# A gated slot-attention layer with a Hadamard feed-forward on eight cores: an earlier clip in the prefix stage, and a last block rooted by GpSimd and stored in two halves

## What was changed

Two parts that do not touch each other.

1. In the prefix stage VectorE clips the scores of visit i + 1 right after the low part of visit i. Before, it did so after the running sum, the low parts of packs and the butterflies of visit i.
2. For the last block GpSimd computes variance + epsilon and raises it to the power -0.5, in place of nine small VectorE instructions. VectorE then norms the block in two halves of 256 columns; the first half is stored by ScalarE's queue, the second by SyncE's.

```diff
--- before.py
+++ after.py
@@ -362,8 +362,8 @@
         gate_done, up_done, f_tanh_ready, f_act_ready, hid_ready, h_hi_ready, h_lo_ready = (
             sem(n) for n in ("gate_done", "up_done", "f_tanh_ready", "f_act_ready", "hid_ready", "h_hi_ready",
                              "h_lo_ready"))
-        y_done, y_added, ln2_stat, ln2_mv, ln2_step, shift_ready, normed2, last_normed, out_stored = (
-            sem(n) for n in ("y_done", "y_added", "ln2_stat", "ln2_mv", "ln2_step", "shift_ready",
+        last_var, last_rooted, y_done, y_added, ln2_stat, ln2_mv, ln2_step, shift_ready, normed2, last_normed, out_stored = (
+            sem(n) for n in ("last_var", "last_rooted", "y_done", "y_added", "ln2_stat", "ln2_mv", "ln2_step", "shift_ready",
                              "normed2", "last_normed", "out_stored"))
 
         def source(name):
@@ -466,13 +466,12 @@
                     sp.wait_ge(w2_stored, 16 * W2_SLICES)
                     sp.dma_start(rows[:, :, :], x_tok).then_inc(rows_in, 16)
 
-            for c in range(NC):
-                if c < NC - 1:
-                    sp.wait_ge(normed2, c + 1)
-                else:
-                    sp.wait_ge(last_normed, 1)
+            for c in range(NC - 1):
+                sp.wait_ge(normed2, c + 1)
                 sp.dma_start(out[:, c, :], rows[:, c, :]).then_inc(out_stored, 16)
-            sp.wait_ge(out_stored, 16 * NC)
+            sp.wait_ge(last_normed, 2)
+            sp.dma_start(out[:, NC - 1, D // 2:D], rows[:, NC - 1, D // 2:D]).then_inc(out_stored, 16)
+            sp.wait_ge(out_stored, 16 * (NC + 1))
 
         @block.gpsimd
         def _(pool):
@@ -520,6 +519,11 @@
                 split_low(*IN_STEP.get(n, []))
             pool.wait_ge(normed, NC)
             split_low(*PACKS[PACK_AT[AT_TAIL[0]]:])
+
+            pool.wait_ge(ln2_mv, NC)
+            pool.tensor_scalar(var[:, NC - 1:NC], mv[:, NC - 1, 1:2], 1.0, EPS, ALU.mult, ALU.add).then_inc(last_var, 1)
+            pool.wait_ge(last_var, 1)
+            pool.tensor_tensor(rstd[:, NC - 1:NC], var[:, NC - 1:NC], minus_half[:, 0:1], ALU.pow).then_inc(last_rooted, 1)
 
         @block.scalar
         def _(act):
@@ -727,6 +731,8 @@
             for c in range(NC - 1):
                 act.activation(rows[:, c, :], rows[:, c, :], ACT.Identity, bias=shift[:, c:c + 1], scale=rstd[:, c:c + 1])\
                     .then_inc(normed2, 1)
+            act.wait_ge(last_normed, 1)
+            act.dma_start(out[:, NC - 1, 0:D // 2], rows[:, NC - 1, 0:D // 2]).then_inc(out_stored, 16)
 
         @block.vector
         def _(dve):
@@ -774,14 +780,17 @@
                     at = span(name)
                     dve.tensor_tensor(lo[:, at], stage_of(name)[0][:, at], hi[:, at], ALU.subtract).then_inc(pack_ready, 1)
 
-            for i in range(VISITS):
-                s, hf, c = visit(i)
+            def clip(i):
                 dve.wait_ge(pre_s_done, i + 1)
                 if i >= 2:
                     dve.wait_ge(pre_lo_ready, i - 1)
                     dve.wait_ge(pre_summed, i - 1)
                 dve.tensor_scalar(e_raw[i % 2], bank[i % 2][:, :], CLAMP, -CLAMP, ALU.min, ALU.max)\
                     .then_inc(pre_clipped, 1)
+
+            clip(0)
+            for i in range(VISITS):
+                s, hf, c = visit(i)
                 sl = i // SLICE_VISITS
                 if i == 0:
                     for k, name in enumerate(PACKS[:BY_DVE]):
@@ -795,6 +804,8 @@
                     butterfly(sl, level, e)
                 dve.wait_ge(pre_hi_ready, i + 1)
                 dve.tensor_tensor(e_lo[i % 2], e_raw[i % 2], e_hi[i % 2], ALU.subtract).then_inc(pre_lo_ready, 1)
+                if i + 1 < VISITS:
+                    clip(i + 1)
                 if i:
                     dve.wait_ge(pre_summed, i)
                 else:
@@ -1080,10 +1091,11 @@
             add_last(NC - 1, 1)
             dve.wait_ge(ln2_stat, NC + 1)
             dve.bn_aggr(mv[:, NC - 1, :], stats[:, NC - 1:, :].rearrange("p a s -> p (a s)")).then_inc(ln2_mv, 1)
-            root_last(slice(NC - 1, NC), 1 + ROOT_STEPS)
-            dve.wait_ge(ln2_step, 2 * (1 + ROOT_STEPS))
-            dve.tensor_scalar(rows[:, NC - 1, :], rows[:, NC - 1, :], mv[:, NC - 1, 0:1], rstd[:, NC - 1:NC],
-                              ALU.subtract, ALU.mult).then_inc(last_normed, 1)
+            dve.wait_ge(last_rooted, 1)
+            for half in range(2):
+                cols = slice(half * D // 2, (half + 1) * D // 2)
+                dve.tensor_scalar(rows[:, NC - 1, cols], rows[:, NC - 1, cols], mv[:, NC - 1, 0:1], rstd[:, NC - 1:NC],
+                                  ALU.subtract, ALU.mult).then_inc(last_normed, 1)
 
         @block.tensor
         def _(pe):
```

## The program it belongs to

```python
def _layernorm(x, axis=-1, eps=1e-05):
    m = jnp.mean(x, axis=axis, keepdims=True)
    v = jnp.var(x, axis=axis, keepdims=True)
    return (x - m) / jnp.sqrt(v + eps)
...
        def _chunk_abc(q, k, v, s):
            scale = q.shape[-1] ** (-0.5)
            z = jax.lax.cumlogsumexp(s, axis=2)
            g = jnp.exp(jnp.concatenate([z[:, :, :1], z[:, :, :-1]], axis=2) - z)
            p = jnp.exp(s - z)
...
            def step_k(hk, x):
                q_t, k_t, p_t, g_t = x
                hk = hk * g_t[:, :, None, :] + k_t[..., None] * p_t[:, :, None, :]
                return (hk, jnp.einsum('bhk,bhkm->bhm', q_t, hk))
            _, okT = jax.lax.scan(step_k, hk0, (qT, kT, pT, gT))
            pvT = jax.nn.softmax(okT, axis=-1)
...
            def step_v(hv, x):
                pv_t, v_t, p_t, g_t = x
                hv = hv * g_t[..., None] + p_t[..., None] * v_t[:, :, None, :]
                return (hv, jnp.einsum('bhm,bhmv->bhv', pv_t, hv))
...
        q = to_heads(hidden_states @ Wq, DK)
        k = to_heads(hidden_states @ Wk, DK)
        v = to_heads(hidden_states @ Wv, DV)
        s = jnp.clip(to_heads(hidden_states @ Ws, M), CLAMP_MIN, CLAMP_MAX)
        o = jnp.transpose(_chunk_abc(q, k, v, s), (0, 2, 1, 3))
        g = (hidden_states @ Wg).reshape(b, t, H, DV)
        o = o * jax.lax.rsqrt(jnp.mean(jnp.square(o), axis=-1, keepdims=True) + EPS) * g_norm_weight
        o = o * (g * jax.nn.sigmoid(g))
        return o.reshape(b, t, VALUE_DIM) @ Wo
...
        up_gate = jnp.einsum('bsd,hd->bsh', x, W1)
        up_lin = jnp.einsum('bsd,hd->bsh', x, W3)
        hidden = jax.nn.silu(up_gate) * up_lin
        hidden = fwht(hidden)
        out = jnp.einsum('bsh,dh->bsd', hidden, W2)
        return out
    x = L0_attn_hidden_states
    x = _layernorm(x + _L0_attn_ref(x, ...), axis=-1)
    x = _layernorm(x + _L0_ffn_ref(x, L0_ffn_W1, L0_ffn_W2, L0_ffn_W3), axis=-1)
    return x
```

## Where the time went without the edit

| what | value |
|---|---|
| median of 3 executions | 630.41 us (629.55 to 687.67) |
| profiled execution, its own time | 628.9 us |
| its span (slowest core, core 6) | 626.7 us |
| spans of the 8 cores | 623.4 to 626.7 us |
| busy: TensorE, VectorE, ScalarE, GpSimd | 606.7, 386.9, 256.4, 178.7 us |
| shares of the chain that ended last | TensorE 84%, VectorE 7%, DMA 3% |
| TensorE busy in the stretch 88 to 160 us | 72.00 us of 72.00 |
| VectorE busy in the same stretch | 62.39 us |

### One profiled run, no edit

The page is one execution under the profiler, slowest core; times in us unless marked ns, Lnnn a source line. Parts: engine busy times, 40 slices in busy tenths (PEclk is TensorE's granted clock), DMA queues, the critical chain, the costliest instruction groups (busy, mean ns, idle before and its releaser), DMA issues.

```text
span 626.7 us, 8348 instructions; the slowest of 8 cores (623.4 to 626.7 us)
## 1 busy us (share of the span) xinstructions
PE 606.7 (97%) x3236; PEld 506.6 (81%) x3236; DVE 386.9 (62%) x677; ACT 256.4 (41%) x428; POOL 178.7 (29%) x130
## 2 busy tenths in 40 slices
PE   7898999999899999999999999999999999999995
PEld 4677778888788888888888888888887988888884
DVE  4778879797765757366672666736679442333335
ACT  4446453435423432536424364333644341333311
POOL 0000000000300540535533355415652652444300
PEclk8999999999999999999999999999999999999998
DMA  8634344231340311201130112301230433331002
GB/s 232 217 134 129 107 135 134 68 101 35 117 153 1 100 35 68 67 2 67 36 101 31 38 33 70 101 0 68 69 102 0 114 123 102 100 101 35 0 1 67
DMA packets 22134, 50.02 MB, mean 80 GB/s; under 512 B 1744, under 2 KB 10064, under 8 KB 21456
## 3 DMA queue, kind: packets, MB, share of 16 engines
q1 hardware_dynamic: 13264, 41.10, 20.5%
q10 hardware_dynamic: 8832, 8.39, 4.2%
HBM read 44.24 MB, written 5.24 MB: 79 GB/s over the span
## 4 chain that ended last, share of the span: by engine, by line
PE 84%; DVE 7%; DMA 3%; ACT 2%; issue 2%; POOL 1%; SPq 0%; ACTq 0%; DVEq 0%; POOLq 0%
PE bank L56 13%; PE bank L58 13%; PE bank L57 13%; PE bank L1263 4%; PE bk_ab L56 3%; PE bk_ab L57 3%; PE bk_ab L58 3%; PE bk_ov L1300 2%; PE bk_ok L1426 2%; PE bank L1268 2%; DMA proj<-w2t 2%; PE bk_ov L56 2%; PE bk_ov L58 2%; PE bk_ov L57 2%; PE bk_u L56 2%
## 5 line engine op out<-in xcount | busy, mean ns | idle before, releaser
L485 POOL TENSOR_TENSOR pack_lo<-stage,pack_hi 128x1024 fp32r<-128x1024 f32 x50 | 119.7, 2419 | 317.4 <-ACT pack_hi L535 298.9
L535 ACT ACTIVATE pack_hi<-stage 128x1024 fp32r<-128x1024 f32 x66 | 66.8, 1044 | 13.5 <-PE bk_ov L58 9.6
L56 PE MATMUL bank<-pack_hi,x_hi 128*128 128x512 f32 x124 | 52.5, 424 | 0.0
L58 PE MATMUL bank<-pack_hi,x_lo 128*128 128x512 f32 x124 | 48.9, 394 | 0.0
L57 PE MATMUL bank<-pack_lo,x_hi 128*128 128x512 f32 x124 | 48.6, 392 | 0.0
L56 PE MATMUL bank<-x_hi,pack_hi 128*128 128x512 f32 x116 | 45.6, 393 | 0.9 <-POOL pack_lo L485 0.9
L58 PE MATMUL bank<-x_hi,pack_lo 128*128 128x512 f32 x116 | 45.2, 390 | 0.0
L57 PE MATMUL bank<-x_lo,pack_hi 128*128 128x512 f32 x116 | 45.1, 389 | 0.0
L755 DVE TENSOR_TENSOR proj<-proj 128x1024 f32<-128x1024 f32 x32 | 38.9, 1220 | 2.9 <-DMA proj<-w2t 2.9
L56 PE MATMUL bank<-ws_hi,pack_hi 128*128 128x512 f32 x88 | 34.8, 395 | 2.7 <-DVE gate L783 2.4
L57 PE MATMUL bank<-ws_lo,pack_hi 128*128 128x512 f32 x88 | 34.3, 390 | 0.0
(11 more groups left out here) (328 smaller groups left out, 1625.5 us busy)
## 6 DMA issues: line engine op xcount, KB each, us to landing
stage<-w SPq DMA_DIRECT2D x16, 512.0 KB, 4.5
stage<-wkv SPq DMA_DIRECT2D x12, 512.0 KB, 4.1
stage<-x_pre SPq DMA_DIRECT2D x11, 512.0 KB, 3.7
proj<-w2t ACTq DMA_DIRECT2D x4, 1024.0 KB, 5.9
w2f<-rows ACTq DMA_DIRECT2D x4, 1024.0 KB, 5.5
stage<-wg SPq DMA_DIRECT2D x8, 512.0 KB, 3.3
stage<-wo SPq DMA_DIRECT2D x8, 512.0 KB, 4.8
stage<-w2f SPq DMA_DIRECT2D x8, 512.0 KB, 4.1
```

Of the source, the lines that this page charges most:

```text
L56: pe.matmul(out, a_hi, b_hi, start=(start and n == 0), stop=False)
L58: last = pe.matmul(out, a_lo, b_hi, start=False, stop=(stop and n == len(terms) - 1))
L485: pool.tensor_tensor(lo[:, at], stage_of(name)[0][:, at], hi[:, at], ALU.subtract).then_inc(pack_ready, 1)
L535: act.activation(parts(name)[0][:, span(name)], raw[:, span(name)], ACT.Copy).then_inc(pack_hi_ready, 1)
```

## On the chip

Faster: a run takes 0.59% less time than it did.

| | kernel before | changed kernel |
|---|---|---|
| executions compared | 628.71 to 630.41 us, median 629.55 | 625.39 and 626.27 us |
| spans of the 8 cores, profiled execution | 623.4 to 626.7 us | 620.9 to 623.4 us |
| median span of the 8 cores | 625.0 us | 622.9 us |

The ratio is 0.9941, 95% interval 0.9919 to 0.9962: 3.7 us faster (629.55 x 0.0059), between 2.4 and 5.1 us. The median over all six executions of the changed kernel, 644.9 us, is not comparable: in four of them some cores were granted a clock of about 0.95 for the whole run, and such executions, which the kernel before has too, are left out.

The account below looks back on a forecast made before the run. The prediction took TensorE, busy 97% of the span, to bound the kernel. From a base of about 630.0 us it took 3.0 us for the clip and 0.7 us for the end, giving 626.3 us, between 624.3 and 628.9 us.

Parts of the forecast that it names:

- TensorE's waits for clips would go: Prefix stage: with the clip right after the previous visit's low part, scores' waits of 2.4 + 0.3 us all go.
- 2.7 us for these waits: Prefix stage: all of the time that TensorE's scores wait for clips, 2.4 + 0.3 us, counted as gain.
- 0.3 us for waits for low parts: Prefix stage: of 3.6 us in three waits for low parts, only 0.3 us gained, at the third.
- nothing downstream would take the gain back: Later prefix stage: work unchanged, and VectorE, 62.39 us busy of 72, can follow a TensorE 3 us ahead.
- the end would give 0.7 us: After the last statistics, taken as serial: about 0.5 us from GpSimd's root, 0.2 us from halved norm and stores.
- the 0.5 us forecast for the root: Last block: GpSimd's variance and root in 1.0 to 1.4 us instead of VectorE's 1.74 us, saving about 0.5 us.
- 1.0 to 1.4 us: Last block: GpSimd's small operation of about 0.3 us with its handover, plus the power, at most 1.02 us.
- half the bytes in the last store would save another 0.2 us: Last block: first store starts about 0.25 us sooner; the last-ending store moves half the bytes after a slightly later norm: 0.2 us.
- its term of 3.0 us: Prefix stage: the earlier clip's whole gain, 2.7 us of waits for clips and 0.3 us for low parts.
- The rival: First visits: VectorE waits for scores, packs come later, TensorE waits, handovers cost more; about 632 us, no separate chance given.

## Review

### Why the time came out as forecast, and which step was wrong

The main cause of the gain is that in the first stage VectorE clips the scores of the next visit sooner, so that TensorE no longer waits for it: with the clip moved alone the kernel took 0.9944 of the time before (interval 0.9926 to 0.9961), with the whole change 0.9941 (0.9919 to 0.9962), and with the new end alone 0.9999 (0.9988 to 1.0011).

1. **That TensorE's waits for clips would go was right.** The stage has 24 visits, each for 128 tokens and half of the slots. Before, score matmuls of three later visits waited for the clips of visits 5, 9 and 4, listed with 1.6, 0.7 and 0.3 us, which VectorE made only after low parts of packs and butterflies. In the changed kernel no score waits for a clip. With the clip moved for those three visits alone the kernel took 0.9936 of the time before (0.9918 to 0.9954).

2. **The size of the clip's gain, 2.7 us for these waits and 0.3 us for waits for low parts, was mis-sized.** The 2.7 us are the idle time that the profile lists, and a wait costs more: TensorE's matmuls start 0.23 us apart in a stream, and 2.03 and 0.34 us apart around the wait listed with 1.65 us, which is 1.91 us lost. From its last wait for a low part (near 28 us) to the end of the stage TensorE took 132.2 us on every core before, 128.3 us with all clips moved and 128.8 us with the three: 3.9 and 3.4 us less. So the three clips hold most of the gain, and the others 0.5 us that the forecast did not have. Of the 0.3 us for low parts nothing is seen: those waits are 1.2 us before and 1.1 us after in the median of the cores, and that stretch begins at 28.3 us before and 29.1 us in the changed kernel (28.6 with the clip alone), with single cores between 26.9 and 30.8 us whatever the kernel. Why it begins so differently stays open. In device time the clip alone gave 3.5 us (2.5 to 4.7) and the three clips 4.0 us (2.9 to 5.2); both intervals hold 3.0 too, so it is the traces that show the term as too small.

3. **That nothing downstream would take the gain back was right.** From the end of the first stage to the aggregate of the last statistics every core of all eight kernels took 458.5 to 458.7 us, with TensorE idle for 1.2 us of the 439 between 170 and 609 us (kernel before). That aggregate started at 619.1 us before and at 616.0 after, by the medians of the cores: the 3.9 us, less the 0.8 us by which the stretch of point 2 began later.

4. **That the end would give 0.7 us was wrong.** The forecast took everything from the last statistics to the end as one serial chain, and so let a quicker root by GpSimd, and with it a quicker norm, end the kernel sooner. The norm did end sooner, by 0.65 us (1.88 us after the start of the last aggregate instead of 2.53), and with the last block normed and stored in one piece by 0.83 us, which is more than the 0.5 us forecast for the root; from the aggregate's end to the norm's start it takes 0.94 us with GpSimd, where the forecast had 1.0 to 1.4 us. But the time with the new end alone was the same to 0.1 us, with an interval from 0.8 us faster to 0.7 us slower that just holds the forecast, and its stretch from the last aggregate to the end of the span was no shorter than before: 5.37 us at its least in both, 5.9 against 5.6 us in the median. The last store shares the queues with the stores of the first three blocks, 256 KB each, issued from 0.09 us ahead of the last aggregate on. Before the change these had just drained on the quiet cores when the last store came (the queues' traffic falls from about 300 to 102 GB/s for 0.4 us), and it took 2.84 to 2.91 us from norm to end on the quickest cores, as long as a store with no other around it (2.82 to 2.98 us). When the norm ends 0.83 us sooner, the stretch from norm to end grows to at least 3.39 us, which fits a store that waits behind the others; only 0.27 us came out at the end where the stretch from the aggregate is shortest (5.10 against 5.37 us), and with two half stores nothing.

5. **That half the bytes in the last store would save another 0.2 us was wrong too.** In the profiles the stretch from the last aggregate to the end of the span is 5.9 us (new end alone) and 6.5 us (changed kernel) in the median of the cores with two half stores, against 5.5 us with one store and the same root; at its least it is 5.37 and 5.50 us against 5.10. Packets of 1 KB are not the reason: two stores that each hold half of the partitions, with packets of 2 KB, gave 6.0 us. Part of it is disturbance that has nothing to do with the form of the store: on some cores of every kernel that stores all four blocks, the one before the change too, the engines stay busy at about 100 GB/s for some 1 us, on several of them before the last block's stores can have begun. Whether a second queue makes this likelier was seen in three profiles only and stays open.

So the total was met by luck, as two errors cancelled: the clip gave more than its term of 3.0 us (3.9 us of TensorE's stage, 3.5 us in device time by itself), and the end gave nothing that could be measured against a term of 0.7. The rival, that packs would come late because VectorE waits for scores ahead of them, had something to it, but no cost is seen: on core 7 VectorE waited 0.54 us for the scores of visit 4 before it clipped them (at 35.62 us), and TensorE waited for no pack there.

### What to carry to other kernels

Where a producer's instruction frees the bottleneck engine, find the few visits in which that engine waits for it, and move it up in front of work that nobody waits for; here three of 24 visits held 3.4 of the 3.9 us. What such a wait costs is counted from start to start of the instructions around it; the listed idle time, 2.7 us here, was too small. The end of a kernel is two chains, the last result and the stream of stores that it joins: when the stream has only just drained as the last store comes, a faster norm buys little more than the gap in the queues' traffic, here 0.27 us of 0.83. Count such a gain on every core, since the metric takes the slowest.

### What the runs showed of the hardware

- In a stream TensorE's matmuls of 512 columns start 0.23 us apart, although the record of each lasts 0.39 us. After a wait the first record lasts 0.50 us and the next matmul starts 0.34 us after it, so that a wait listed with 1.65 us costs 1.91 us.
- GpSimd's power of one column takes 0.55 us (128x1) and that of four columns 1.02 us (128x4), so more than a third of the 1.02 us does not go with the size (an estimate from these two: 0.39 us and 0.16 us a column). A handover to GpSimd took 0.09 us (616.85 to 616.94) and one back to VectorE 0.03 us (617.76 to 617.79), while each small VectorE instruction of the old root took a step of 0.19 to 0.20 us.
- A store of 256 KB takes 2.4 to 2.5 us from issue to landing alone; the median of four in a row was 2.6 to 3.0 us on cores with steady traffic and 3.1 to 3.9 us on the others, the worst of which have the engines busy but moving about 100 GB/s for some 1 us. The Trainium skill, on the page DMA: Bandwidth & Descriptors, section Latency and other measured facts, has an access latency of HBM of 0.2 us on average and 2 us at high load. That would fit such troughs, but no run here separates HBM from other causes.
